# Routed feed-forward: ten buffers of rows and weights, and ten tiles per turn of the loop

### Which function is being tuned?

```python
gate_logits = xf @ Wg + bg                       # xf: (4096, 64), 8 experts
top_w, top_i = jax.lax.top_k(gate_logits, 2)
top_w = softmax(top_w)
w_dense = sum(one_hot(top_i, 8) * top_w[..., None], axis=1)
for e in range(8):
    h = gelu(xf @ W1[e] + b1[e])                 # 64 -> 256
    out += w_dense[:, e:e+1] * (h @ W2[e] + b2[e])   # 256 -> 64
```

### Which lines change?

`LAP` is 10 in place of 6. `pay`, `w1s` and `yo` have ten buffers, a turn holds ten tiles, and the 60 tiles take six turns (four of them in the hardware loop) in place of ten (eight in the loop). A turn's head loads 20 registers on each of TensorE, ScalarE, VectorE and SyncE in place of 12.

```diff
@@ -69,7 +69,7 @@
 CAP = NT * P + P
 FILL = PAIRS2 * CAP
 DISP_ROWS = FILL + P
-LAP = 6
+LAP = 10
 NTI = 60
 NLAP = NTI // LAP
 WARM = 14
```

### What does the profiler show before the change?

The page is one execution under the profiler, slowest core; times in us unless marked ns, Lnnn a source line. Parts: engine busy times, 40 slices in busy tenths (PEclk is TensorE's granted clock), DMA queues, the critical chain, the costliest instruction groups (busy, mean ns, idle before and its releaser), DMA issues. The chain is left out here.

```text
span 1029.6 us, 20068 instructions
## 1 busy us (share of the span) xinstructions
PE 727.9 (71%) x5058; PEld 565.8 (55%) x5059; DVE 550.9 (53%) x2070; ACT 467.0 (45%) x1563; POOL 345.9 (34%) x537
## 2 busy tenths in 40 slices
PE   0602986896999999948347777873986617777875
PEld 0302865795566666627236666753874605666664
DVE  4403897484777777758404434343976722443333
ACT  1202553473788888844014434431755203443442
POOL 1001344101444444334703333344312741333333
PEclk9955787697999999975569999895995558999898
DMA  8331000000000000001653233321000292333331
GB/s 241 117 122 47 1 0 1 1 1 1 2 0 1 0 0 0 1 5 40 137 111 94 85 102 96 87 65 41 1 4 2 71 163 84 92 101 98 89 91 28
DMA packets 58277, 57.19 MB, mean 56 GB/s; under 512 B 8870, under 2 KB 55488, under 8 KB 57716
## 3 DMA queue, kind: packets, MB, share of 16 engines
q1 hardware_dynamic: 46996, 45.10, 15.8%
q0 software_dynamic: 6912, 8.53, 3.0%
q10 hardware_dynamic: 4320, 3.00, 1.8%
HBM read 42.29 MB, written 23.45 MB: 64 GB/s over the span
## 5 line engine op out<-in xcount | busy, mean ns | idle before, releaser
L1591 ACT ACTIVATE f_h<-psum,par 128x128 f32<-128x128 f32 x480 | 137.1, 369 | 175.4 <-PE psum L1558 173.4
L1567 PE MATMUL psum<-par,f_h 128*128 x960 | 146.9, 299 | 4.0 <-ACT f_h L1591 4.0
L1567 PEld LDWEIGHTS psum<-par,f_h 128*128 128x128 f32 x960 | 123.4, 201 | 19.7 <-issue 6.8
L1035 ACT ACTIVATE l_pr<-psum,l_nm 128x256 f32<-128x256 f32 x256 | 118.4, 482 | 14.4 <-DVE l_nm L1066 14.3
L1613 DVE TENSOR_TENSOR f_yu<-psum,f_b2r 128x64 f32<-128x64 f32 x240 | 42.5, 218 | 132.9 <-PE psum L1567 131.3
L1642 POOL DMA_INDIRECT out<-f_yo,f_pay x60 | 58.9, 982 | 123.6 <-DVE f_yo L1621 119.5
L1642 POOL DMA_INDIRECT t_mid<-f_yo,f_pay x60 | 59.0, 983 | 121.2 <-DVE f_yo L1621 117.7
L1063 DVE TENSOR_REDUCE l_sm<-psum 128x4 f32<-128x1024 f32 x64 | 78.4, 1224 | 22.6 <-PE psum L948 21.6
L1558 PE MATMUL psum<-f_xt,f_w1s 64*128 64x128 f32 x960 | 90.5, 309 | 0.0
L1546 PE MATMUL psum<-con,f_pay 128*128 128x128 f32 x120 | 38.4, 320 | 63.6 <-DMA f_w1s<-pairs 53.7
L1606 DVE COPY f_xt<-psum 128x128 f32<-128x128 f32 x120 | 34.5, 287 | 90.8 <-PE psum L1546 69.4
(11 more groups left out here) (285 smaller groups left out, 1547.8 us busy)
## 6 DMA issues: line engine op xcount, KB each, us to landing
f_w1s<-pairs SPq DMA_DIRECT2D x120, 128.0 KB, 2.1
f_pay<-disp SPq DMA_DIRECT2D x120, 97.5 KB, 1.9
disp<-mc_fill ACTq DMA_DIRECT2D x30, 97.5 KB, 9.1
disp<-mc_fill SPq DMA_DIRECT2D x28, 97.5 KB, 7.2
xf<-x_feat SPq DMA_DIRECT2D x2, 1024.0 KB, 9.5
pairs<-weights SPq DMA_DIRECT2D x4, 448.0 KB
pairs<-weights SPq DMA_DIRECT2D x4, 384.0 KB
par<-small SPq DMA_DIRECT2D x1, 1312.0 KB
```

The lines of the kernel that those rows point to most:

```text
L1035: last = nc.scalar.activation(pr[c][:, u, :], unit(c % 2, u), ACT.Exp, bias=nm[c][:, u:u + 1], scale=SCALE, accum_out=z[c][:, u:u + 1])
L1567: last = nc.tensor.matmul(YY[1 - p][:, 2 * C * e:2 * C * (e + 1)], hh[1 - p][:, e, b, :], w2p[:, ds(at[e * LAP + u] + b * C, 2 * C)], star ...
L1591: last = nc.scalar.activation(hh[p][:, e, b, :], H[p][e][:, b * P:(b + 1) * P], ACT.Gelu, bias=b1[:, ds(at[e * LAP + u] + b, 1)])
```

### How fast was the old version?

| | us |
|---|---|
| median of 2 runs | 1035.34 (1035.21 to 1035.46) |
| the profiled execution | 1031.38 |
| its span | 1029.6 |
| TensorE busy in the span | 727.9 |
| VectorE busy | 550.9 |
| ScalarE busy | 467.0 |
| GpSimd busy | 345.9 |

### Faster or slower?

The edit saved 7.2% of the run time.

| | before | after |
|---|---|---|
| median of 2 runs, us | 1035.34 | 961.24 (960.5 to 961.98) |
| ratio | | 0.9284, 95% interval 0.9244 to 0.9324 |
| the profiled execution, us | 1031.38 | 960.5 |
| its span, us | 1029.6 | 958.8 |
| TensorE busy, us | 727.9 | 704.9 |

The account below looks back on a forecast made before the run. Six buffers were taken to bound both tile loops through a ring of waits for loads. Ten would bring 2.63 to 2.30 us a tile, over 60 tiles x 2 layers saving 40 us: 996 us, between 972 and 1020.

Parts of the forecast that it names:

- the direction: Whole kernel: faster by over 2% with chance 0.83, within 2% 0.13, slower 0.04.
- the cause: Both loops over tiles: six buffers bind; with ten, TensorE's wait for loads (27.7 us in the second loop) all but vanishes.
- the pace of the engines: Both loops with ten buffers: engines set the pace, 1.90 us undisturbed, 2.15 us at best, taken as 2.3 us a tile.
- The step that failed: Both loops: 2.3 us a tile taken in place of 2.15 at best, for two-deep PSUM and activation buffers.
- give-back: Both loops: two-deep PSUM and activation buffers give part back, so 2.3 us a tile instead of 2.15 at best.
- the heads: Starts of turns in both loops: 20 registers cost 2 to 3 us of bubble per ten tiles, 0.25 us a tile.
- A reading: Second layer's loop before: transposes from 863.8 to 1013.8 us read as about 2.63 us a tile.
- The ring: Both loops: scatter, SyncE's load six tiles later, weights landing, transpose; about 15.8 us long, allowing 1.6 us a tile with ten buffers.
- The rival: Both loops: longer heads and larger body stall each turn 10 us or more, about 1058 us; slower overall had chance 0.04.
- The clock: TensorE's granted clock should not lose by the change; in the attention slices it is high with TensorE busy nine tenths.

### Why was the prediction wrong: the direction and the cause held, the pace of the engines was set too slow?

**The cause: right.** The prediction said that six buffers bound both loops and that ten would free them. With twelve buffers, and the registers' loads at the head of every six tiles as before, the kernel took 952.52 us, 0.9254 of before, as good as the change itself (961.24 us, 0.9284). With the turn alone made longer, twelve tiles on six buffers, it took 1017.62 us, and with twelve buffers in these turns of twelve 959.1 us; those two kernels differ in the number of buffers and in nothing else. The main cause of the 74 us is therefore the number of buffers: TensorE no longer waits for the next tile's load (27.7 us in 27 waits in the second loop before; 1.4 us in two after, in TensorE's weight load), and a tile takes 1.97 to 2.01 us instead of 2.63. These waits are not all of it: the second loop became 38.9 us shorter, and what made up the other 11 us was not separated, beyond the part of the clock below.

**The step that failed: "I take 2.3 us, as the two-deep PSUM and activation buffers give part back".** The prediction had 1.90 us for an undisturbed tile, 0.25 us for its share of the turn's head, 2.15 us "at best", and then took 2.3. The trace after shows an undisturbed tile at 1.84 us, nearly without exception inside a turn, and TensorE 95% busy (104.52 us in the 110 us from 835 to 945). So the two-deep PSUM and activation buffers took nothing back that this trace shows. A head of 20 registers costs 1.25 to 1.70 us, not 2 to 3. The sum by what was measured: (2.63 - 1.99) x 60 x 2 = 77 us, with 1.99 as the mean of both layers, where (2.63 - 2.30) x 60 x 2 = 40 us was forecast. Of the 37 us between them the 0.15 us of give-back, which had no row behind it, is 18 us; the pace of 1.90 in place of 1.84 us is 7 us; and the heads, reckoned at 0.25 us a tile where heads and the loop's start together came to 0.15 us, are 12 us. The fastest pace already stood in the trace of before: 1.90 us was the third interval behind a head, as it still is after the change, and 1.84 us stood elsewhere (863.84 to 865.68 to 867.52 us).

**A reading: off by a little.** The prediction took 2.63 us a tile from 57 transposes that start between 863.8 and 1013.8 us. These are 56 intervals, hence 2.68 us; 2.63 is nevertheless the pace of the whole loop, by luck of the division (155.4 us for 59 intervals), so nothing hung on it.

**The ring: right in its conclusion, wrong in its make-up.** The ring is the round of waits that a buffer goes through: load, TensorE's transpose and products, scatter, and the next load into the same buffer. The prediction took one ring of 6 x 2.63 = 15.8 us, for six tiles, and hence 1.6 us a tile with ten buffers. With SyncE's registers loaded tile by tile, the ring with six buffers is 9.63 us, and four tiles go round in it, since TensorE transposes tile i+1 before it finishes tile i-1: 2.41 us a tile. With five buffers it is 9.1 us for three tiles (1100.85 us in all), with four 10.7 us for two (1342.82 us). So the 15.8 us were the time of a turn and not the length of one ring: six tiles at 2.41 us take 14.5 us, and about 1.3 us are left for SyncE's head, although 3.8 us lie between its issues on either side of it. The run bears this out: with SyncE's head alone taken out the kernel took 1007.81 us in place of 1032.59, 24.8 us for 20 turns, 1.2 us each. For ten buffers both counts allow less than 1.84 us (9.63 / 8 = 1.20 without heads), so the verdict did not hang on it. For seven or eight it would: without the heads N - 2 tiles at 1.84 us must cover 9.63 us, so N is at least 5.2 + 2, which makes eight, an estimate; neither was run.

**The rival: it fell.** Longer heads and a larger loop body were to stall each turn by 10 us. After the change the dearest head costs 1.70 us, turns of twelve on six buffers were faster than before and not slower (1017.62 us), and twelve buffers gave 959.1 us with turns of twelve and 952.52 us with heads every six tiles, intervals overlapping. Its 1058 us did not follow from its own terms either: twelve turns with 10 us each are 120 us, which with the forecast gain of 40 us makes about 1115 us.

**The clock: right that nothing is lost.** The granted clock rose from 0.95 and 0.96 of full speed in the two loops to 0.99 and 1.00, and TensorE's busy time in them fell from 246.05 to 221.36 us for the same instructions, as the windows show, first of before and then of after (stretch and length; busy time of TensorE, of its weight load, of VectorE, ScalarE and GpSimd; clock; DMA share; GB/s):

```profile
532.00:688.00 156.00, 123.10 (x987) 99.15 (x987) 61.09 (x288) 67.49 (x233) 55.02 (x56) 0.95 0.33 93
858.00:1015.00 157.00, 122.95 (x993) 98.71 (x992) 62.25 (x288) 67.65 (x234) 55.02 (x56) 0.96 0.33 92
```

```profile
535.00:655.00 120.00, 111.38 (x993) 92.42 (x991) 59.67 (x286) 67.62 (x233) 54.76 (x56) 0.99 0.45 123
825.00:943.00 118.00, 109.98 (x993) 91.16 (x991) 59.78 (x286) 67.60 (x233) 54.76 (x56) 1.00 0.45 125
```

In the second loop before, the clock fell three times after the loop's start, each time behind a wait of 1.8 to 2.5 us for a load (0.76 of full speed from 935 to 942 us, 0.57 from 967 to 975); behind one more such wait, of 2.4 us at 903.39, it did not. The Trainium skill, "TensorE: Matmul & The Clock Gate", section "What's actually happening", says that the throttled state is the default and activity releases it; these windows agree, and so does the 0.58 of full speed with four buffers, where TensorE stood idle for about 3.3 us before a pair of tiles. How far the waits cost time with no fall of the clock is seen in the two kernels with turns of twelve: the second loop took 143.7 us with six buffers and 117.6 us with twelve, at granted clocks of 1.00 and 0.99. For the change itself the part of the clock was not separated. An estimate from the windows is 0.05 x 156 + 0.04 x 157 - 0.01 x 120 = 13 us of full speed withheld before and granted after, out of 76 us; the falls of the clock stood behind waits for loads, so this is counted as a part of what the buffers brought.

### What carries over to other kernels?

Follow the chain of waits once round and count the tiles that start on the way: an in-order engine that first waits for tile i+1 and then finishes tile i-1 takes two buffers out of the count, so the ring holds N - 2 tiles and not N, and whatever the issuing engine does between two loads is part of it (here 3.8 us once a turn, of which 1.2 us showed in the time). When a ring is widened until it no longer binds, take the pace from the shortest undisturbed interval in the trace and add only bubbles that rows show; here a discount without a row took 18 us of a forecast gain of 58 us. Buffers beyond what frees the ring bring nothing: twelve and ten measured alike.

### What did the runs show of the hardware?

The load of a turn's registers has a price, and it differs by engine. On VectorE twelve registers took 0.85 us (L1672 in the chain of before) and twenty 1.37 us (at 887.36 us after). SyncE loads its twelve as two times six, and each six took about 0.73 us in one turn and about 1.3 us in the next, by turns, so 1.4 or 2.6 us for twelve. Why SyncE needs more than VectorE is not explained here.

In the ring of 9.63 us about half is the time from issue to landing of two transfers: the load of the weights, 128 KB, took 2.0 to 2.3 us in the chains, and a scatter of 128 rows, 32 KB, mostly 2.2 to 2.8 us. The Trainium skill, "DMA: Bandwidth & Descriptors", section "Anatomy of one DMA — SWDGE (gpsimd) path", gives about 2.0 us of fixed cost for each DMA that GpSimd issues. The scatters, which are of that kind, agree: they lie a little above it. The DMA engines were busy for 0.33 of the time in the loops before and for 0.45 after, so their total bandwidth was not the limit.
